# A BitLinear GLU in seven-product block form: the next unit's first product ahead of a unit's last in groups 0 and 1, and the ternary sums, row sums and half sums in other places

**Profile.** The page is one execution under the profiler, slowest core; times in us unless marked ns, Lnnn a source line. Parts: engine busy times, 40 slices in busy tenths (PEclk is TensorE's granted clock), DMA queues, the critical chain, the costliest instruction groups (busy, mean ns, idle before and its releaser), DMA issues.

```text
span 1487.8 us, 32909 instructions
## 1 busy us (share of the span) xinstructions
PE 1437.3 (97%) x12868; PEld 1268.1 (85%) x12868; DVE 1089.1 (73%) x1489; ACT 707.8 (48%) x1158; POOL 736.0 (49%) x876
## 2 busy tenths in 40 slices
PE   6888999998999999999999999999999999999997
PEld 5776887887888888888888888888888888888885
DVE  6776775875767778676777867677786767777666
ACT  6777553434535354453535445353544535354342
POOL 3684105783636446354645545464554546455340
PEclk9999999999999999999999999999999999999999
DMA  5477785646667556766656666765566666556523
GB/s 157 184 259 233 209 212 163 194 126 199 188 173 206 165 181 189 199 188 181 205 158 182 191 195 188 194 203 151 183 192 194 184 191 206 149 185 187 173 107 85
DMA packets 175574, 271.75 MB, mean 183 GB/s; under 512 B 125248, under 2 KB 125824, under 8 KB 158400
## 3 DMA queue, kind: packets, MB, share of 16 engines
q1 hardware_dynamic: 174816, 269.39, 61.3%
q10 hardware_dynamic: 608, 0.30, 0.1%
HBM read 212.63 MB, written 27.39 MB: 161 GB/s over the span
## 4 chain that ended last, share of the span: by engine, by line
PE 83%; POOL 8%; issue 3%; DVE 2%; DMA 2%; ACT 2%; SPq 0%; DVEq 0%; POOLq 0%; ACTq 0%
PE banks L1393 70%; PE banks L1543 11%; PE banks L1367 1%; POOL stage L539 1%; PE banks L1532 1%; DMA hT<-xs 1%; POOL tmpw L546 1%; DMA wwin<-ws_scratch 1%; POOL tmpw L556 1%; POOL xs L581 1%; POOL stage L550 1%; DVE h L1059 1%; POOL tmpw L553 1%; POOL ssum L565 0%; DMA xres<-in_x_dram 0%
## 5 line engine op out<-in xcount | busy, mean ns | idle before, releaser
L1393 PE MATMUL banks<-hT,wwin 128*128 128x256 f16 x7680 | 871.8, 274 | 26.0 <-ACT ta L737 8.6
L1393 PEld LDWEIGHTS banks<-hT,wwin 128*128 128x128 f16 x7680 | 751.5, 98 | 122.0 <-issue 8.6
L1393 PE MATMUL banks<-hT,wres 128*128 128x256 f16 x3072 | 358.2, 273 | 2.6 <-DVE wres L999 2.6
L1393 PEld LDWEIGHTS banks<-hT,wres 128*128 128x128 f16 x3072 | 300.7, 98 | 38.2 <-DVE hT L1175 2.3
L639 POOL TENSOR_TENSOR stage<-q 128x256 f16<-128x256 f16 x112 | 88.5, 790 | 388.8 <-DVE q L1069 388.8
L1020 DVE TENSOR_TENSOR tcd<-banks,tcd 128x512 f32<-128x512 f32 x128 | 88.1, 688 | 187.1 <-PE banks L1393 187.1
L1050 DVE TENSOR_TENSOR runmax<-tcd,runmax 128x1024 f32<-128x1024 f32 x112 | 155.9, 1392 | 70.1 <-ACT tcd L763 68.1
L772 ACT ACTIVATE tcd<-tcd,unscale 128x512 f32<-128x512 f32 x128 | 92.5, 722 | 136.5 <-DVE tcd L1020 136.5
L737 ACT COPY ta<-banks 128x512 f32<-128x512 f32 x128 | 75.1, 586 | 170.9 <-PE banks L1393 170.9
L1059 DVE TENSOR_TENSOR h<-h,banks 128x1024 f32<-128x1024 f32 x128 | 154.7, 1210 | 0.0
L780 ACT ACTIVATE tcd<-banks,unscale 128x512 f32<-128x512 f32 x128 | 88.1, 688 | 126.8 <-PE banks L1393 126.3
(11 more groups left out here) (146 smaller groups left out, 1396.0 us busy)
## 6 DMA issues: line engine op xcount, KB each, us to landing
wwin<-ws_scratch SPq DMA_DIRECT2D x120, 1280.0 KB, 5.9
xres<-in_x_dram SPq DMA_DIRECT2D x68, 256.0 KB, 6.7
out_dram<-xres SPq DMA_DIRECT2D x128, 128.0 KB, 2.5
xin<-in_x_dram SPq DMA_DIRECT2D x60, 256.0 KB, 4.3
ws_scratch<-wwin SPq DMA_DIRECT2D x8, 1280.0 KB, 5.8
stage<-in_L_cond_up_w_dram SPq DMA_DIRECT2D x16, 512.0 KB, 4.9
sc<-scale_scratch SPq DMA_DIRECT2D x60, 128.0 KB, 4.4
q<-in_L_cond_down_w_dram SPq DMA_DIRECT2D x2, 1024.0 KB, 7.4
```

The lines of the kernel that those rows point to most:

```text
L1393: last = pe.matmul(ps[:, jj * TH:(jj + 1) * TH], wtile(u, w, w_part, jj, k), hT[:, par, a, a_part, k, :], start=fresh and first, stop=jj = ...
```

**Starting point.**

- median of three runs: 1481.78 us
- the profiled execution: 1489.6 us, its span 1487.8 us
- TensorE (PE) busy: 1437.3 us, 97%
- VectorE (DVE) busy: 1089.1 us, 73%
- ScalarE (ACT) busy: 707.8 us, 48%
- GpSimd (POOL) busy: 736.0 us, 49%
- chain of waits, share of PE: 83%
- mean granted TensorE clock: 0.993

**Task.**

```python
scale = cond @ norm_w.T + 1.0                      # x: (64, 128, 512), cond: (64, 128)
ms = jnp.mean(x * x, axis=-1, keepdims=True)
h = x * (scale[:, None, :] * jax.lax.rsqrt(ms + 1e-6))
u = h @ up_w.T                                     # up_w: (4096, 512)
val, gate = jnp.split(u, 2, axis=-1)
h = val * jax.nn.gelu(gate, approximate=False)
s = 127.0 / jnp.clip(jnp.max(jnp.abs(h), axis=-1, keepdims=True), 1e-5, None)
hq = jnp.clip(jnp.round(h * s), -128.0, 127.0) / s
ws = 1.0 / jnp.clip(jnp.mean(jnp.abs(down_w)), 1e-5, None)
wq = jnp.clip(jnp.round(down_w * ws), -1.0, 1.0) / ws   # down_w: (512, 2048)
out = hq @ wq.T + x
```

**Modification.** In groups 0 and 1 the first product of the next unit is issued between p4 and p3 of a unit, its copy on ScalarE stands ahead of the unit's gelu, and the turned weight blocks follow the products in the new order. Of the four ternary sums per block pair, three are made for six of the eight pairs behind the preparation of group 2, and for two pairs in group 2; the fourth, which overwrites a block, stays in group 2. The absolute row sums of the down weights are spread over units 0 and 1 of group 1, and what depends on them (mean, rounding, clipping, turning) comes in units 2, 3, 4, 5 in place of 1, 2, 3, 5. At the start, norm_w is loaded by the sync engine's queue, both pairs of squares precede the row scaling and the row sums, VectorE scales the second pair, and the order of splits is another. The diff, cut to its core:

```diff
+        ROUND_ORDER = (2, 1, 3, 0)
         vb = tmpw[:, :, :, :].rearrange("p s j n -> p (s j n)")[:, 0:FF // 2].bitcast(F16)
-
+        vb_home = [vb, vb, vb, stage_flat[:, 0:FF // 2].bitcast(F16)]
 
...
                 load_weights(NU + u, u)
-                if u in (2, 3, 4):
-                    turn_down(u - 2)
-                if u == 2:
-                    load_residual(0, 0)
-                    load_residual(0, 1)
+                if u == 1:
+                    sp.wait_ge(wT_ready, 7 * NU)
+                    sp.dma_start(raw[0], downw_t[0]).then_inc(raw_loaded, 16)
+                if u in (3, 4, 5):
+                    turn_down(u - 3)
                 if u == 3:
                     turn_first(2, 0, 0)
                 if u == 4:
@@ -486,6 +486,8 @@
                     load_x(2, 1)
                 if u == 6:
                     turn_down(3)
+                    load_residual(0, 0)
+                    load_residual(0, 1)
                 if u == 7:
                     turn_first(2, 1, 0)
...
-            def sum_ternary(k):
+            def sum_ternary(k, made):
 
                 if k == 0:
                     pool.wait_ge(down_turned, 16 * KD)
-                    pool.wait_ge(down_ready, TG)
                 pool.tensor_tensor(tern_t1(k), tern_block(k, 0, 1), tern_block(k, 0, 0),
                                    ALU.subtract).then_inc(tsum_ready, 1)
-                pool.wait_ge(tsum_ready, 4 * k + 1)
-                pool.tensor_tensor(tern_block(k, 0, 1), tern_block(k, 1, 1), tern_block(k, 0, 1),
-                                   ALU.subtract).then_inc(tsum_ready, 1)
+                pool.wait_ge(tsum_ready, made + 1)
                 pool.tensor_tensor(tern_t2(k), tern_block(k, 1, 1), tern_t1(k),
                                    ALU.subtract).then_inc(tsum_ready, 1)
-                pool.wait_ge(tsum_ready, 4 * k + 3)
+                pool.wait_ge(tsum_ready, made + 2)
                 pool.tensor_tensor(tern_t4(k), tern_block(k, 1, 0), tern_t2(k),
+                                   ALU.subtract).then_inc(tsum_ready, 1)
+
+            def sum_third(k, made):
+
+                if k == 0:
+                    pool.wait_ge(down_ready, TG)
+                pool.wait_ge(tsum_ready, made)
+                pool.tensor_tensor(tern_block(k, 0, 1), tern_block(k, 1, 1), tern_block(k, 0, 1),
                                    ALU.subtract).then_inc(tsum_ready, 1)
 
             def sum_quantised(g, k):
@@ -656,12 +663,16 @@
                         split_rows(g + 1, 0)
                     if k == 3:
                         split_sums(g + 1, 0)
+                    if first and k in (4, 5):
+                        sum_ternary(k + 2, 22 + 4 * (k - 4))
                     if first:
-                        sum_ternary(k)
+                        sum_third(k, (18, 19, 20, 21, 25, 29, 30, 31)[k])
                 split_rows(g + 1, 1)
                 split_sums(g + 1, 1)
 
             prepare(2)
+            for k in range(NU - 2):
+                sum_ternary(k, 3 * k)
             group(2, True)
             with pool.Fori(0, 5) as r:
...
             for p in range(2):
                 act.wait_ge(x0_loaded[p], 32)
                 for half in range(2):
                     square(2 * p + half, 2 * p + half, xres[:, p, half, :])
-                if p == 1:
-                    sum_rows(0, 0)
-                    sum_rows(0, 1)
-                act.wait_ge(rstd_ready, 2 * p + 2)
-                for half in range(2):
-                    w = xres[:, p, half, :]
-                    at = 2 * p + half
-                    act.activation(w, w, ACT.Copy, scale=rstd[:, at:at + 1]).then_inc(xn_ready, 1)
+            act.wait_ge(rstd_ready, 2)
+            for half in range(2):
+                w = xres[:, 0, half, :]
+                act.activation(w, w, ACT.Copy, scale=rstd[:, half:half + 1]).then_inc(xn0_ready, 1)
+            sum_rows(0, 0)
+            sum_rows(0, 1)
...
             weight_high(2, 1)
             weight_high(2, 2)
             sum_rows(3, 0)
+            copy_p1(2, 2)
             gelu1(0, 1)
...
             for c in range(2, NU):
                 more = c + 1 < NU
-                copy_p1(c, c)
                 magnitude(0, c - 1)
                 if c == 5:
...
                 if more:
                     weight_high(c + 1, 5)
+                if more:
+                    copy_p1(c + 1, c + 1)
                 gelu1(0, c)
                 if more:
...
-                if c == 7:
-                    sum_magnitudes(2, 1)
-                    sum_magnitudes(3, 0)
-                    sum_magnitudes(3, 1)
-            magnitude(0, NU - 1)
 
             def group(g, more, rounding=False):
 
                 for u in range(NU):
                     n = g * NU + u
-                    copy_p1(n, u)
+                    if u == 0 or not rounding:
+                        copy_p1(n, u)
+                    if rounding and u == 0:
+                        magnitude(0, NU - 1)
                     if u > 0:
                         magnitude(g, u - 1)
                     if more:
@@ -943,17 +951,25 @@
                         if u in (1, 6):
                             square_pair(g + 1, u // 6)
                     copy_u2(n, u)
+                    if rounding and u == 1:
+                        sum_magnitudes(3, 1)
                     copy_p7(g, u)
+                    if rounding and u == 0:
+                        sum_magnitudes(2, 1)
                     if more:
                         if u == 4:
                             high_sums(g + 1, 0)
                         if u == 7:
                             high_rows(g + 1, 1)
-                    if rounding and u in (1, 2, 3, 5):
-                        add_round(min(u - 1, 3), 0)
+                    if rounding and u in (2, 3, 4, 5):
+                        add_round(u - 2, 0)
                     gelu2(n, u)
-                    if rounding and u in (1, 2, 3, 5):
-                        add_round(min(u - 1, 3), 1)
+                    if rounding and u == 0:
+                        sum_magnitudes(3, 0)
+                    if rounding and u in (2, 3, 4, 5):
+                        add_round(u - 2, 1)
+                    if rounding and u < NU - 1:
+                        copy_p1(n + 1, u + 1)
                     gelu1(g, u)
...
                 dve.wait_ge(raw_magic, 2 * i + 2)
-                if i > 0:
+                if i in (1, 2):
                     dve.wait_ge(down_turned, 16 * i)
-                dve.tensor_scalar(vb, raw[ROUND_ORDER[i]], ROUND, 1.0, ALU.subtract, ALU.min).then_inc(vb_ready, 1)
+                dst = vb_home[i]
+                dve.tensor_scalar(dst, raw[ROUND_ORDER[i]], ROUND, 1.0, ALU.subtract, ALU.min).then_inc(vb_ready, 1)
                 dve.wait_ge(vb_ready, i + 1)
-                dve.tensor_scalar(vb, vb, -1.0, None, ALU.max).then_inc(vmin_ready, 1)
+                dve.tensor_scalar(dst, dst, -1.0, None, ALU.max).then_inc(vmin_ready, 1)
...
+            dve.wait_ge(rstd_ready, 4)
+            for half in range(2):
+                w = xres[:, 1, half, :]
+                dve.tensor_scalar(w, w, rstd[:, 2 + half:3 + half], None, ALU.mult).then_inc(xn1_ready, 1)
...
+            row_scales(1)
...
                 value1(n, u)
                 if u == 0:
-                    dve.wait_ge(asum_ready, 2 * KD)
-                    dve.tensor_reduce(asum1[:, :], asum[:, :], AX_X, ALU.add).then_inc(asum1_ready, 1)
                     token_scales(0)
+                if u == 2:
+                    weight_mean()
                 tile_of_unit(1, u)
                 gate2(n, u)
                 if u == 0:
@@ -1288,11 +1309,12 @@
                 if u < NU - 1:
                     quant_scale(0, u + 1)
                 value2(n, u)
-                if u == 0:
-                    weight_mean()
+                if u == 1:
+                    dve.wait_ge(asum_ready, 2 * KD)
+                    dve.tensor_reduce(asum1[:, :], asum[:, :], AX_X, ALU.add).then_inc(asum1_ready, 1)
                 glu2(n, u)
-                if u in (1, 2, 3, 5):
-                    clip_down(min(u - 1, 3))
+                if u in (2, 3, 4, 5):
+                    clip_down(u - 2)
...
+            def first_product(g, u, par, preparing):
+
                 n = g * NU + u
-                ps = f_ps[u % 2]
-
-                def turn_behind(k):
-                    if preparing:
...
                 if preparing:
                     ready_block(u, V1)
-                product(ps, u, V1, A11, par, True).then_inc(p1_ready, 1)
-                turn_behind(0)
...
+                ahead = g < 2
+
+                def turn_behind(k):
+                    if preparing:
+                        for c, i in turns(u, k):
+                            turn_weights(c, i)
+
+                if u == 0 or not ahead:
+                    first_product(g, u, par, preparing)
+                if u == 0 and preparing:
```

(92 more changed lines are left out.)

**Outcome.** Change in run time: +0.32%.

The changed kernel takes 1485.69 us (median of 13 runs), the kernel before 1479.89 us in the runs beside it: a ratio of 1.0032, interval 1.0023 to 1.0041. The change made the kernel slower by 5 to 6 us (4.7 by the ratio, 5.8 by the medians), where 17 us of gain was forecast.

The account below looks back on a forecast made before the run. TensorE was taken to set the pace, busy for 1437.3 of 1487.8 us. Terms of 3.5 + 5 + 8 + 0.5 = 17 us gave 1465 us, range 1457 to 1475.

Parts of the forecast that it names:

- the idle times before the sixth product: Group 0: TensorE's waits of 2.09, 2.09 and 1.33 us for ScalarE's copy of p1 mostly go; credited 3.5 us.
- start and smaller waits: Start of the kernel and smaller waits elsewhere: together they bring 0.5 us.
- The row sums at the start of group 1: End of group 0: 3.13 us wait behind six row sums, about 3 us slow clock; 5 of 6.1 us credited.
- The ternary sums in group 2: Eighteen sums leave GpSimd in group 2; TensorE's waits of 2.79 and 4.84 us and slow matmuls shrink, 8 of 9.3 us.
- The wait for streamed weights in group 1: Group 1: 2.92 us wait comes from the DMA queue; turns of down weights only move a unit later; credited nothing.
- the rival of 24 us from late turns: Later turns delay weights of unit 7, group 2 and first down product, 8 us each; 1489 us; chance of slower 0.05.

**Why the prediction was wrong.**

**The main cause: with the next unit's first product (p1) ahead of a unit's last (p3), group 0 got slower.** Put back alone in the changed kernel, the old order in group 0 gave 1476.8 us in place of 1485.7; put alone into the kernel before, the new order raised its time by a ratio of 1.0059 (9 us). The prediction read the idle times before the sixth product (p6; 2.09, 2.09, 1.33 us, waiting for ScalarE's copy of p1) as time to be won, and credited 3.5 us. The waits did go, and the time rose: this is the step that failed. The two waits of 2.09 us stand in units 3 and 6, where VectorE scales rows of the next group for 3.04 us, and the copy stood in ScalarE's order behind a cast of these rows. Timeline of ScalarE, before:

```profile
74.10 0.62 ACT L698 CAST xs<-xin 128x512 f16<-128x512 f32 x1 [2.83 <-DVE xin L1008]
...
74.93 0.58 ACT L737 COPY ta<-banks 128x512 f32<-128x512 f32 x1
```

The same scaling also holds back VectorE's `h` of the unit before, and with it a loop that the copy of p1 had no part in and that paced the unit. The moved product lies in that loop. Here it is in unit 3 of the kernel after: start, us, engine, instruction.

```profile
79.89 3.05 DVE L1024 SCALAR_TENSOR_TENSOR xin<-xin,rstd,sc 128x512 f32<-128x512 f32 x2
...
84.06 0.74 DVE L1056 SCALAR_TENSOR_TENSOR h<-ta,unscale,tcd 128x512 f32<-128x512 f32 x1
...
84.83 1.06 ACT L774 ACTIVATE tcd<-h 128x1024 f32<-128x1024 f32 x1 [0.93 <-DVE h L1056]
...
86.73 0.60 ACT L754 COPY tb<-banks 128x512 f32<-128x512 f32 x1
...
87.48 1.47 PE L1415 MATMUL banks<-hT,wwin 128*128 128x256 f16 x12 [2.62 <-ACT tb L754]
...
90.51 1.47 PE L1415 MATMUL banks<-hT,wwin 128*128 128x256 f16 x12 [1.12 <-ACT tcd L779]
...
92.25 1.47 PE L1415 MATMUL banks<-hT,wres 128*128 128x256 f16 x12
...
94.00 1.47 PE L1415 MATMUL banks<-hT,wwin 128*128 128x256 f16 x12
...
95.54 0.71 ACT L791 ACTIVATE tcd<-banks,unscale 128x512 f32<-128x512 f32 x1
...
97.40 1.41 DVE L1056 SCALAR_TENSOR_TENSOR h<-ta,unscale,tcd 128x512 f32<-128x512 f32 x1
```

VectorE scales the rows and writes unit 2's h, ScalarE takes its magnitude, casts two weight blocks and only then, in its order, copies p6's bank into `tb`; p5, which adds to that bank, waits for the copy, then come p4, the new p1 (wres, 92.25 us), p3, the gelu, and the h of unit 3. The same unit with the scale table early and the old order in group 0 (1470.5 us):

```profile
72.66 0.74 DVE L1054 SCALAR_TENSOR_TENSOR h<-ta,unscale,tcd 128x512 f32<-128x512 f32 x1
73.12 1.47 PE L1413 MATMUL banks<-hT,wwin 128*128 128x256 f16 x12 [2.09 <-ACT ta L748]
...
75.33 0.60 ACT L754 COPY tb<-banks 128x512 f32<-128x512 f32 x1
...
76.61 1.47 PE L1413 MATMUL banks<-hT,wwin 128*128 128x256 f16 x12
...
79.13 1.47 PE L1413 MATMUL banks<-hT,wwin 128*128 128x256 f16 x12 [0.61 <-ACT tcd L779]
...
80.94 1.47 PE L1413 MATMUL banks<-hT,wwin 128*128 128x256 f16 x12
...
83.01 0.71 ACT L791 ACTIVATE tcd<-banks,unscale 128x512 f32<-128x512 f32 x1
...
85.56 1.40 DVE L1054 SCALAR_TENSOR_TENSOR h<-ta,unscale,tcd 128x512 f32<-128x512 f32 x1
```

From h to the copy of `tb` it is 2.67 us in both. From that copy to the gelu it is 7.68 us in the old order and 8.81 in the new: p5's start to p3's start grew by 2.2 us (from 4.33 to 6.52), of which 1.75 are the p1 with its turned block, and two slacks of half a us, one between the copy and p5 and one between p3 and the gelu, hid 1.1 of it. VectorE gave 0.7 us back (2.55 to 1.86 us from gelu to h), so this loop grew by 0.4 us; the five loops from unit 1's h to unit 6's grew by 0.4 to 1.5 us each, the last with 1.2 us of slow clock in it, from 72.0 us to 76.2. With p1 moved alone they grew from 74.0 to 78.1. The 2.09 us before p6 were a wait beside a loop that was late as well; once p6 could go, p5 waited instead (2.62 us). Slow clock behind these longer waits is part of the cost, but not a fixed one: from 55 to 145 us the mean granted clock was 0.98 in the changed kernel and 0.94 with p1 moved alone, against 1.00 and 0.98 in two executions of the kernel before. The product, its copy and the turned blocks were moved together, so that their order costs is shown by the runs, while how it splits over the loop is read from traces; a kernel in which VectorE scales the rows elsewhere was not tried. Of the 9 us of the kernel with p1 moved alone, 6 stand in its trace before the first down product; the rest falls into later groups, which that change does not touch, and stays open.

**The second cause, not in the sum: the scaling of the scale table moved behind the first splits.** The prediction gave 0.5 us to start and smaller waits and did not follow who waits for the table. Its store went out at 28.8 us in place of 14.8, the sync engine issues the next stage load behind it, ScalarE waited 7.24 us for that stage, and TensorE 7.47. Put back alone it brought 6 us, with the order of p1 15 us (1470.5 us). In its section on GpSimd's path, the Trainium skill ("DMA: Bandwidth & Descriptors", Anatomy of one DMA — SWDGE (gpsimd) path) says that any semaphore wait happens on the issuing sequencer before dispatch; the trace agrees for the sync engine's queue: the load is issued at 33.70 us behind the late store and two loads, at 30.78 in the kernel before, and at 27.22 with the table put back. The rest of the new start was worth more than the 0.5 us: with the table and the order of group 0 put back, p2 of unit 1 starts at 41.20 us, where a second execution of the kernel before has 43.70.

**The row sums at the start of group 1 (credited with 5 us).** The 3.13 us for `ta`, ScalarE's copy of p1, were real: a second trace of the kernel before has them again. The 3 us of slow clock behind them were not: there the next twelve matmuls took 1.47 us, not 2.72. And the sums' removal bared the next wait, for the turned sums of x: 2.53 us in the changed kernel, 1.70 with the scale table and the order of group 0 put back, 1.26 with that order put back alone. So 0.6 to 1.9 us was to be had at this place, and group 1 as a whole shows no clear gain: from its first product to the first down product it takes 80.6 to 85.0 us in the four traces of kernels that have the change there, and 81.4, 81.4, 82.9 and 87.5 in the four that do not.

**The ternary sums in group 2 (credited with 8 us).** Mechanism right, size off: moved alone they brought 6 us (1475.1 us, ratio 0.9960). The 4.84 us at the start of group 3, with 1.7 us of slow clock, belonged mostly to one execution; a second one shows 0.60, and the kernel with p1 moved alone, whose group 2 is that of before, 0.41.

**The wait for streamed weights in group 1 (credited with nothing).** Of the four traces in which group 1 has its old order, one has this wait (2.92 us) and three have none. All four in which the rounding and turning of the down weights come a unit later have it, with 1.53 to 3.55 us. So the later turns seem to cost about 2 us here, which no run isolates; the rival of 24 us from late turns did not come.

**The base.** The profiled execution (1489.6 us) lay 8 to 10 us above the medians of its kernel (1481.8 of three runs, 1479.9 of thirteen), and the sum took waits out of it as if every run had them.

**What to carry to other kernels.**

A wait at which an engine stops is worth its length only if nothing else in the loop is late as well: follow the loop once around (here h, magnitude, copy, p5, p4, p3, gelu, h) and put a moved instruction where it does not lengthen it. When an instruction off TensorE's path moves, look for its readers in the DMA queue too, since one late store there holds back the loads issued after it. If the profiled execution lies well above the median, take a second trace before its idle times are counted as gain.

**What was not expected of the hardware.**

Two executions of one kernel differed by 9.5 us in span (1487.8 and 1478.3), and several differences lie in single waits: 4.84 us against 0.60 for the same turned operand, 2.92 against none for the same weight stream, and matmuls at the slow clock behind a wait of 3.13 us in one and not in the other. It goes the other way too: behind the same wait of 2.09 us in unit 6, twelve matmuls took 1.47 us in the first execution and 2.10 in the second.
